# ScalarE instead of SyncE issues the stores of a weight fold, each one step behind its eviction

## The diff under test

`store_fold` moves from the program of SyncE to that of ScalarE. There each store is put one step behind its eviction (after the next silu, or after the two stores of the hidden tile, where the phase has one at that spot). SyncE's program keeps `load_piece`, `load_w2` and `load_t1` in their order. Sizes, buffers and semaphores stay.

```diff
@@ block.sync
-            def store_fold(u):
-                eng.wait_ge(fold_free, u + 1)
-                c, a = u % NF1 // HT, u % HT
-                dst = t1_wr[a, :, :, c * 512:(c + 1) * 512] if u < NF1 else w2x_wr[TT + a, :, c, :]
-                eng.dma_start(out=dst, in_=cols(foldev, u % 4, 512)).then_inc(fold_out[u % 4], 16)
...
                 if n == F2_AT:
-                    store_fold(NF1 - 1)
                     for v in range(8):
                         load_t1(v)
                 for u in fold_items(n):
-                    if u not in (0, NF1):
-                        store_fold(u - 1)
                     if u < NF1:
                         if u + 4 < NF1:
                             load_w2(u + 4)
                     elif u - NF1 + 8 < NF2:
                         load_t1(u - NF1 + 8)
-                    if u == NF1 + NF2 - 1:
-                        store_fold(u)
@@ block.scalar
+            def store_fold(u):
+                (the same five lines)
...
+                def store_behind(m):
+                    if m in behind:
+                        store_fold(behind[m])
+
                 copy_product(n, "M3")
                 evict_behind("M3")
                 if gate and n >= 2:
                     store_hid(n - 1)
+                store_behind("M3")
                 evict_behind("M5")
                 if gate:
                     silu(n, "c12")
+                store_behind("M5")
                 copy_product(n, "M4")
                 evict_behind("M4")
                 if gate:
                     silu(n, "c21")
+                store_behind("M4")
                 copy_product(n, "M1")
                 evict_behind("M1")
+                store_behind("M1")
                 evict_behind("M7")
                 if gate:
                     silu(n, "c11")
+                store_behind("M7")
+                if gate:
                     silu(n, "c22")
```

More of the change, by code:

```diff
@@ L795, in evict_fold @@
                                scale=1.0 if u < NF1 else float(1.0 / np.sqrt(H))).then_inc(fold_free, 1)
+            def store_fold(u):
+                eng.wait_ge(fold_free, u + 1)
+                c, a = u % NF1 // HT, u % HT
+                dst = t1_wr[a, :, :, c * 512:(c + 1) * 512] if u < NF1 else w2x_wr[TT + a, :, c, :]
+                eng.dma_start(out=dst, in_=cols(foldev, u % 4, 512)).then_inc(fold_out[u % 4], 16)
             def copy_product(n, m):
```

## The program it belongs to

```python
xn = layernorm(x)                                   # x: 8 x 2048 x 2048, one row of 8 per core
q, k = xn @ Wq.T, xn @ Wk.T                         # rank 64; scores are the same for all heads
attn = softmax(q @ k.T) @ (xn @ Wv.T) @ Wo.T
hidden = silu(xn @ W1.T) * (xn @ W3.T)              # 2048 x 8192
hidden = fwht(hidden)                               # Walsh-Hadamard transform over the 8192, / sqrt(8192)
out = x + attn + hidden @ W2.T
```

## Baseline

| what | value |
|---|---|
| median of 3 runs | 3443.74 us (lowest 3435.52) |
| the profiled execution: its time, span of its slowest core | 3427.33 us, 3425.6 us |
| PE, DVE, ACT, POOL busy | 3274.0 us (96%), 1496.6 (44%), 793.2 (23%), 652.0 (19%) |
| fold's first pass on PE (first to last fold) | 550.5 to 1449.0 us |
| fold's second pass on PE | 1475.7 to 2195.2 us |
| chain of waits: shares of PE, DMA, issue, DVE, POOL | 83%, 9%, 3%, 3%, 2% |
| chain, lines with DMA | s_w2x<-foldev 4%, w2f<-w 3% |
| fold's stores, issue to landing (median) | 6.1 us to s_t1, 4.8 us to s_w2x |
| 1 MB pieces wst<-w, issue to landing (median) | 6.7 us |
| W2 tiles w2f<-w, issue to landing (median) | 5.9 us |

### One profiled run, no edit

One profiled execution on the slowest core, in us unless ns is written; L12 is line 12 of the kernel. 1 busy time (PEld: TensorE's weight loads), 2 busy tenths in 40 slices (PEclk: granted clock), 3 DMA queues, 4 the chain that ended last, 5 costly groups with the idle time before them and its releaser, 6 DMA issues.

```text
span 3425.6 us, 47295 instructions; the slowest of 8 cores (3411.8 to 3425.6 us)
## 1 busy us (share of the span) xinstructions
PE 3274.0 (96%) x14928; PEld 1474.9 (43%) x15232; DVE 1496.6 (44%) x2048; ACT 793.2 (23%) x1271; POOL 652.0 (19%) x721
## 2 busy tenths in 40 slices
PE   7999999999999999989999999999999999999999
PEld 3544344444444444434444444444444444444444
DVE  3405725777777766756767676770000000000000
ACT  1522213333333333333434434320000000000000
POOL 3121312444444434311212121210000000000000
PEclk9999999999999999999999999999999999999999
DMA  9653424676767676646565655449778669558553
GB/s 305 218 166 129 163 77 142 190 224 195 224 197 216 200 208 196 197 154 202 184 189 184 190 184 188 155 114 314 218 238 241 191 205 279 181 177 283 181 172 111
DMA packets 288994, 666.49 MB, mean 195 GB/s; under 512 B 61808, under 2 KB 168304, under 8 KB 242160
## 3 DMA queue, kind: packets, MB, share of 16 engines
q1 hardware_dynamic: 241408, 578.91, 54.5%
q10 hardware_dynamic: 44896, 75.61, 6.6%
q0 software_dynamic: 2448, 8.91, 0.7%
HBM read 521.24 MB, written 134.22 MB: 191 GB/s over the span
## 4 chain that ended last, share of the span: by engine, by line
PE 83%; DMA 9%; issue 3%; DVE 3%; POOL 2%; SPq 1%; ACT 0%; DVEq 0%; POOLq 0%; ACTq 0%
PE ps L1013 35%; PE ps L1038 31%; PE ps L922 6%; PE ps L903 5%; DMA s_w2x<-foldev 4%; PE ps L988 3%; DMA w2f<-w 3%; DVE wc L616 1%; DMA arena<-s_w2x 1%; DMA wof<-wo 1%; POOL w2b L531 1%; DVE rt L642 1%; POOL wc L524 1%; PE ps L964 0%; PE ps L951 0%
## 5 line engine op out<-in xcount | busy, mean ns | idle before, releaser
L1038 PE MATMUL ps<-arena 128*128 128x512 bf16 x5017 | 1100.0, 379 | 7.5 <-DMA arena<-s_w2x 2.1
L1013 PE MATMUL ps<-xnT,wc 128*128 128x512 bf16 x4005 | 947.2, 380 | 4.8
L1038 PEld LDWEIGHTS ps<-arena 128*128 128x128 bf16 x5120 | 499.9, 98 | 607.4 <-issue 2.5
L1013 PE MATMUL ps<-xs,wc 128*128 128x512 bf16 x3029 | 729.2, 384 | 11.9 <-POOL w2b L531 6.9
L642 DVE TENSOR_TENSOR rt<-rt,ps 128x512 f32<-128x512 f32 x768 | 515.1, 685 | 501.9 <-PE ps L1013 474.5
L1013 PEld LDWEIGHTS ps<-xnT,wc 128*128 128x128 bf16 x4096 | 397.8, 98 | 480.0 <-issue 5.9
L717 DVE TENSOR_TENSOR outb<-ps,xr 128x1024 f32<-128x1024 f32 x30 | 35.3, 1219 | 1002.7 <-PE ps L1038 1002.7
L1013 PEld LDWEIGHTS ps<-xs,wc 128*128 128x128 bf16 x3072 | 302.1, 99 | 364.1 <-issue 18.3
L616 DVE TENSOR_TENSOR wc<-wst 128x512 bf16<-128x512 f32 x512 | 396.5, 795 | 0.0
L794 ACT ACTIVATE foldev<-ps 128x512 bf16<-128x512 f32 x512 | 304.1, 594 | 311.0 <-PE ps L988 182.5
L522 POOL CAST wc<-wst 128x512 bf16<-128x512 f32 x256 | 196.2, 787 | 823.5 <-PE ps L1013 801.8
(11 more groups left out here) (42 smaller groups left out, 702.3 us busy)
## 6 DMA issues: line engine op xcount, KB each, us to landing
arena<-s_w2x SPq DMA_DIRECT2D x160, 1024.0 KB, 5.7
wst<-w SPq DMA_DIRECT2D x128, 1024.0 KB, 6.7
w2f<-w SPq DMA_DIRECT2D x256, 256.0 KB, 5.9
s_hid<-hout ACTq DMA_DIRECT2D x128, 256.0 KB, 2.8
s_t<-foldev SPq DMA_DIRECT2D x256, 128.0 KB, 6.1
t1b<-s_t SPq DMA_DIRECT2D x256, 128.0 KB, 4.6
s_w2x<-foldev SPq DMA_DIRECT2D x256, 128.0 KB, 4.8
arena<-s_hid SPq DMA_DIRECT2D x32, 1024.0 KB, 11.2
```

The lines of the kernel that those rows point to most:

```text
L1013: mm = eng.matmul(bank(PROD.index(m)), wc_part(mat, m, k // 4)[:, (k % 4) * 128:(k % 4 + 1) * 128], cols(xop, k, 512), start=(k == 0), sto ...
L1038: return eng.matmul(bank(blk % 2 * 4 + tt), res_slot(tb, g)[:, k * 512 + tt * 128:k * 512 + (tt + 1) * 128], cols(w2x_slot(n), k, 512), st ...
```

## On the chip

The kernel needs nearly the same time, 0.48% less.

The changed kernel took 3424.05 us (median), the kernel before 3438.23 us beside it. The ratio is 0.9952, with a 95% interval of 0.9929 to 0.9976: a gain of half a per cent, some 16 us, where 75 us were forecast.

What follows compares the result with a forecast made beforehand. TensorE was taken to set the pace in the fold stages, losing 86.3 us at the fold. Savings of 35.6 (evictions), 34 (W2 casts) and 10 (restarts), less 5 (ScalarE's issues), gave about 75 us less: 3369 us, range 3340 to 3415.

Steps and rivals of the forecast that it cites:

- Both have one origin, SyncE's program order.: Fold stages: TensorE's waits for W2's cast (43.8 us) and the previous eviction (35.6 us) come from stores queued behind 1 MB pieces.
- 34 us of that wait: TensorE's wait for the cast of W2: two thirds of 50.7 us saved, as W2 loads can run ahead.
- The wait for evictions, 35.6 us, should nearly vanish.: TensorE at the fold's matmuls: its 35.6 us waiting for the previous eviction nearly goes once stores leave SyncE's pieces.
- ScalarE waits 120.3 us for landings, and TensorE's 35.6 us follow from it.: ScalarE, four evictions after a store, waits for its landing: 88.6 us in the first pass, 31.7 us in the second.
- Restart of TensorE, 0.15 us for each of some 70 stalls.: TensorE after its stalls: an estimated allowance for restarting, 10 us of gain in all.
- 5 us for ScalarE's issues: ScalarE: 512 more transfers at about 0.4 us, 207 us mostly in gaps, charged as 5 us of loss.
- the slower outcome through them: Issues on ScalarE delay evictions 0.3 us at half of 512 folds, W2 waits stay: about 3485 us; no separate chance.
- The 10.9 us wait for the first t1 tile stays.: TensorE's wait for the first t1 tile: 10.9 us unchanged, since that load is tied to the phase's head.

## Afterwards

### Why the prediction was wrong

The forecast was 3369 us, a gain of 75 us; the gain was some 16 us, 0.9952 of the time before. The direction was right, and the size failed in the step that gave all of TensorE's losses one origin.

- *"Both have one origin, SyncE's program order."* This is the step that failed: the prediction put both of TensorE's waits at the fold, for the cast of W2 and for the eviction before, down to stores and loads standing behind the 1 MB pieces. The main cause of the small gain is that TensorE's fold stalls on the order of work in other engines' programs, which the change leaves as it was. In the first pass GpSimd does the sums for product M2 ahead of the cast that TensorE needs next. With the changed kernel and only those casts moved ahead of the sums, TensorE's wait for casts fell from 51.7 to 8.0 us on one core, and the time to 0.9829 of the kernel before. The prediction credited 34 us of that wait to the stores' move. It measured 1.7 us as a mean of the cores (48.7 to 47.0 us).
- *The wait for evictions, 35.6 us, should nearly vanish.* It went from 34.7 to 32.3 us as a mean of the cores. On the traced cores the 24.8 us of stalls with a store's landing behind them went, and 22.1 us came at a fold soon after, where ScalarE's eviction stands behind a copy that waits for VectorE (2.6 us before). VectorE ran at the same pace in both kernels; TensorE's stall on the landing had hidden that it was late, so one of the two waits was paid for both. Putting that one eviction ahead of the copy removed half of the stalls and gave 7 to 9 us of second pass; the rest moved one fold on, behind a store that waits for VectorE as well. So in the second pass VectorE's backlog is the limit right behind the stores. That TensorE would run free of stalls with less work on VectorE was not tried.
- *ScalarE waits 120.3 us for landings, and TensorE's 35.6 us follow from it.* ScalarE's wait was there, and it did fall, to 14.0 us. But only 24.8 us of TensorE's waits had a landing behind them, all in the second pass; the 88.6 us that ScalarE waited for landings in the first pass held TensorE up nowhere. What ScalarE no longer waited for landings it waited for TensorE and VectorE, 117 us more. With the casts moved ahead of the sums and the eviction ahead of the copy, the two places of the stores made the first pass less than 2 us different, although ScalarE waited 68.6 us there for landings with the stores on SyncE.
- *Restart of TensorE, 0.15 us for each of some 70 stalls.* The size was right: by the matmuls' rows a restart costs 0.16 us. But the stalls stayed, so there was nothing to win, and a larger term was missing, the clock. With the casts moved, the first pass of one core became 64.5 us shorter for 43.7 us of waits, and some 12 us of the difference are time at the lower level of the clock: half of the 16 stalls of 2.09 us were followed by a stretch at 1.2 GHz.
- *5 us for ScalarE's issues, and the slower outcome through them.* An issue takes 0.53 us at the median in the first pass and 0.33 us in the second. With both orders changed, one of 0.42 us stands ahead of a late eviction in the second pass; at 13 such stalls that would be 5 us, an estimate, so the charge may be right. Their cost was not measured alone. The outcome that was feared, 3485 us, didn't come.
- *The 10.9 us wait for the first t1 tile stays.* It did, with 9.9 to 11.8 us in every trace.

What the change is worth is 16 us with the old orders of work and 19.6 us with both new ones (GpSimd's casts ahead of its sums, ScalarE's eviction ahead of its copy). As a mean of the traced cores it is 7 and 14 us, 6 and 12 us of it in the second pass. The Trainium skill, page "Perfetto Trace Analysis", section "DMA Optimizations", says that it may help to give loads to one issuing engine and stores to another. The runs here agree, with 0.5% as the size.

The Trainium skill, page "DMA: Bandwidth & Descriptors", section "Issuing engines are not separate DMA queues", says that transfers run on the same 16 DMA engines whichever engine starts them, and that several issuers save only the sequencer's time. The trace agrees on the sharing: in the changed kernel a store that ScalarE issued at 1930.53 us, 0.6 us after SyncE began to issue two pieces of 1 MB, landed 8.3 us later, where the median was 3.7 us. On the saving it differs: the place behind a waiting piece in SyncE's program, and not issue time alone, had held the stores. In the kernel before, a tile evicted by 1926.18 us had its store issued at 1931.66 us, in an issue of 0.38 us; in the changed kernel the store of the same tile was issued at 1926.32 us.

### What to carry to other kernels

A wait that names an engine ("TensorE waited for GpSimd's cast") is only the first step: look at what that engine did just before. If it was busy, look to the order of its program first, and not to the queue that feeds it; here 26 of 37 stalls on the cast were of this kind. And before a wait is counted as gain, ask which wait of the critical engine would end last without it: ScalarE's waits for landings fell by 106 us, and the kernel gained about 16.

### What the runs showed of the hardware

A stall of TensorE of about 2 us can cost more than itself. Behind the one at 959.29 us the granted clock was 0.61 for 4 us, with 13 matmuls where 20 ran in the next 4 us; behind one of the same length at 1186.94 us it stayed at 1.00. Of 16 such stalls in the first pass of one core 8 were followed by the lower clock. Why those 8 and not the others, the runs do not show. Removing the stalls shortened that core's first pass by about 1.5 times their length: some 12 us of it is the clock, and some 6 us, an estimate, the restart of TensorE at 0.16 us a stall.

A store on another engine's queue still lands late behind large loads: issued 0.6 us after SyncE began to issue two pieces of 1 MB, one of ScalarE's took 8.3 us, where the median was 3.7 us.
